# A mixture-of-experts block on one core: turning the Silu products with the matrix engine instead of by DMA transposes

## The chip, the cores and the metric

One core of a Trainium2 chip. The metric is the device time of one execution in microseconds (us); the kernel before has a median of 433.26 us over three runs. TensorE (PE) multiplies, VectorE (DVE) and ScalarE (ACT) do elementwise work, GpSimd (POOL) issues the gathers and scatters, SyncE (SP) issues DMAs.

## The reference

Two steps, each with a residual. Only the second is touched by the change.

```python
x = x + xattn(layernorm(x), ctx, ...)          # 2048 rows of 256, 16 heads, 64 keys
# FFN: 8 experts, inner width I = 704, top 2 of 8 by softmax of the router
gate = silu(xf @ w_gate[e].T)
up   = xf @ w_up[e].T
down = (gate * up) @ w_down[e].T
out  = sum over the two chosen experts of weight * down
x = x + out
```

## The kernel before

The attention stage runs first, then the routing: the 2 x 2048 row-expert pairs are sorted by expert into `TILES` = 39 tiles of 128 slots, each of one expert. `e_reg` holds the expert number of each tile; PE reads it into a register (`expert_of`, L1395) and addresses the weights with it. Everything below is per tile t and runs 39 times, in an order written out by hand per engine; all engines meet only by semaphores.

- POOL: `gather(t)` (L545) fetches 128 rows of the normalised input from HBM into one of ZS = 3 row buffers `z_in`; `add_rows(t)` (L553) adds the weighted result to `out` by an indirect DMA, after the one before it has landed. Gathers stand six tiles ahead of `add_rows` in its program.
- PE: `turn_z(t)` (L1351) transposes the row tile (2 transposes, float32). ACT's `z_high` (L761) and DVE's `z_low` split it into two float16 parts.
- PE: `gate_up(t)` (L1360): four groups c of 6 matmuls of 352 columns; c = 0, 1 are the gate, c = 2, 3 the up products, in four PSUM banks.
- ACT: `act_tile` (L766): two Silu of 352 columns into `gate` (L771), `z_high(t+1)`, and a float16 copy of the products `hid` (L781) into `h_rows`.
- DVE: `hidden(t)` (L1060): two products of 352 columns (L1065) into `hid`; `z_low(t+1)` (L943); `rows_low(t)` (L1077): the low float16 parts (L1080, L1081). The 704 products of a row are 5 chunks of 128 and one of 64; the low part of the last chunk stands in the other half of that chunk.
- SP: a DMA transpose of `h_rows` (L420) into `ht`, two buffers, which lie in `z_s` (even t) and `head_work` (odd t).
- PE: `down(t)` (L1378): 17 matmuls of 256 columns from `ht` (L1387 to L1391) into `ps_y`; the last one, L1391, uses 64 rows of weights and data. `down(t-2)` follows `gate_up(t)` and `turn_z(t+1)` in PE's order, two tiles behind.
- DVE: `weigh(t)` (L1069): the result times the slot's weight (L1074), which `add_rows` waits for.

In the first eight tiles ACT's `down_high` (L758) and DVE's `down_low` (L1086, at the end of a tile's DVE work) also split the down weights of one expert each, and the last expert's gate/up weights are split in tiles 1 to 3. Between `gate_up(1)` and `gate_up(2)` PE multiplies out the map of slot weights into `ps_y` (L1409); DVE copies it (L1107, `w_ready`), and the first `down`, which stands behind `gate_up(2)`, waits for that. ACT and DVE loop over tiles 9 to 36, two in an iteration; PE, SP and POOL are written out.

PE's order from tile 2 on:

```python
gate_up(t, expert_of(t))
turn_z(t + 1)
down(t - 2, t % 2, (t - 2) // 2, expert_of(t - 2))
```

Of the kernel before, what the change touches and what calls it, by code (L numbers as in the profile page):

```python
# [57 lines left out]
LOOPS = (TILES - 3) // 2  # L58
ZS = 3
# [5 lines left out]
EARLY = E  # L65
# [7 lines left out]
def block_kernel(nc, x, ctx_t, mask, wq, wk, wv, wo, w_router, w_gu, w_dn, out):  # L73
    ctx = ExitStack()
    with ctx:
# [53 lines left out]
        def cut(words, region=None):  # L129
# [30 lines left out]
        hid = cut(I, region_b)  # L160
        h_rows = cut(2 * I, region_b).bitcast(F16).rearrange("p (s n) -> p s n", s=2)
# [31 lines left out]
        HP = 2 * IC - 1  # L193
        y_out = xn[:, 0:2]
        ht = [v.bitcast(F16).rearrange("p (c n) -> p c n", c=HP)
              for v in (z_s[:].rearrange("p a n -> p (a n)")[:, 0:I],
                        head_work[:, 0:I])]
# [49 lines left out]
        pg = psum[:, 0:4]  # L247
        ps_y = psum[:, 6]
# [18 lines left out]
        waited = sem("waited")  # L267
# [60 lines left out]
        hhi_ready = sem("hhi_ready")  # L328
        hlo_ready = sem("hlo_ready")
        h_turned = [sem(f"h_turned{i}") for i in range(2)]  # L330
# [93 lines left out]
        def _(pool):  # L424
# [155 lines left out]
            for t in range(ZS):  # L580
                gather(t)
# [3 lines left out]
            for t in range(ZS, ZS + 3):  # L585
                gather(t)
            pool.wait_ge(idx_ready, 2)
            for t in range(TILES):
                if t + ZS + 3 < TILES:
                    gather(t + ZS + 3)  # L590
                add_rows(t)
# [5 lines left out]
        def _(act):  # L597
# [168 lines left out]
            def act_tile(t, s, turn, last=False, prepare=None):  # L766
                for c in range(2):
                    act.wait_ge(gu_prod, 4 * t + c + 1)
                    act.wait_ge(hid_ready, 2 * t + FIRST)
                    act.sem_inc(waited, 1)  # L770
                    act.activation(gate[:, c * CW:(c + 1) * CW], pg[:, c, 0:CW], ACT.Silu,  # L771
                                   scale=inv_tile[:, bass.ds(t, 1)]).then_inc(gate_ready, 1)
                if not last:
                    act.wait_ge(gu_prod, 4 * t + 4)
                    z_high(t + 1)
                if prepare is not None:
                    down_high(prepare)
                act.wait_ge(hid_ready, 2 * t + 2 + FIRST)
                if turn is not None:
                    act.wait_ge(h_turned[s], 16 * turn)  # L780
                act.activation(h_rows[:, s, 0:I], hid, ACT.Copy).then_inc(hhi_ready, 1)  # L781
# [4 lines left out]
            for t in range(EARLY + 1):  # L786
                act_tile(t, t % 2, t // 2 if t > 1 else None, prepare=t if t < EARLY else None)
                if 0 < t <= KC:
                    high(E - 1, t - 1)
            with act.Fori(EARLY // 2, LOOPS) as r:  # L790
                act_tile(2 * r + 1, 1, r)
                act_tile(2 * r + 2, 0, r + 1)
            act_tile(TILES - 2, 1, LOOPS)
            act_tile(TILES - 1, 0, LOOPS + 1, last=True)
# [3 lines left out]
        def _(dve):  # L798
# [261 lines left out]
            def hidden(t):  # L1060
                for c in range(2):
                    dve.wait_ge(gu_prod, 4 * t + 3 + c)
                    dve.wait_ge(gate_ready, 2 * t + c + 1 + FIRST)
                    dve.wait_ge(hlo_ready, t)
                    dve.scalar_tensor_tensor(hid[:, c * CW:(c + 1) * CW], pg[:, 2 + c, 0:CW],  # L1065
                                             uinv_tile[:, bass.ds(t, 1)], gate[:, c * CW:(c + 1) * CW],
                                             ALU.mult, ALU.mult).then_inc(hid_ready, 1)

            def weigh(t, s, turn):  # L1069

                dve.wait_ge(y_prod, t + 1)
                if turn is not None:
                    dve.wait_ge(added[s], 16 * turn)
                dve.tensor_scalar(y_out[:, s], ps_y[:, 0:D], w_slot[:, bass.ds(t, 1)], None, ALU.mult)\  # L1074
                    .then_inc(y_ready, 1)

            def rows_low(t, s):  # L1077
                at_last = (IC - 1) * P
                dve.wait_ge(hhi_ready, t + 1)
                dve.tensor_tensor(h_rows[:, s, I:I + IL], hid[:, at_last:], h_rows[:, s, at_last:I], ALU.subtract)  # L1080
                dve.tensor_tensor(h_rows[:, s, I + IL:], hid[:, 0:at_last], h_rows[:, s, 0:at_last],  # L1081
                                  ALU.subtract).then_inc(hlo_ready, 1)
# [8 lines left out]
            rows_low(0, 0)  # L1091
            down_low(0)

            def dve_tile(t, s, turn, last=False, prepare=None, first=False):
                hidden(t)
                if not last:
                    z_low(t + 1)
                rows_low(t, s)
                if prepare is not None:
                    down_low(prepare)  # L1100
                if not first:
                    weigh(t - 2, s, turn)

            dve_tile(1, 1, None, first=True, prepare=1)
# [15 lines left out]
            for t in range(2, EARLY + 1):  # L1120
                dve_tile(t, t % 2, (t - 2) // 2 if t > 3 else None, prepare=t if t < EARLY else None)
                if t < 2 + KC:
                    low(E - 1, t - 2)
            with dve.Fori(EARLY // 2, LOOPS) as r:
                dve_tile(2 * r + 1, 1, r - 1)
                dve_tile(2 * r + 2, 0, r)
            dve_tile(TILES - 2, 1, LOOPS - 1)
            dve_tile(TILES - 1, 0, LOOPS, last=True)
            weigh(TILES - 2, 1, (TILES - 2) // 2)
            weigh(TILES - 1, 0, (TILES - 1) // 2)  # L1130
# [3 lines left out]
        def _(pe):  # L1134
# [225 lines left out]
            def gate_up(t, e):  # L1360
                pe.wait_ge(zhi_ready, t + 1)
                pe.wait_ge(zlo_ready, t + 1)
                for c in range(4):

# [11 lines left out]
                    last.then_inc(gu_prod, 1)  # L1376

            def down(t, s, turn, e):  # L1378
                pe.wait_ge(h_turned[s], 16 * (turn + 1))
                pe.wait_ge(y_ready, t)  # L1380
                ht_hi, ht_lo = ht[s][:, 0:IC], ht[s][:, IC:]

                def rows(part, c, p=P):
                    return dn[0:p, bass.ds(e, 1), part, c].rearrange("p o n -> p (o n)")
# [9 lines left out]
            def expert_of(t):  # L1394
                return pe.value_load(e_reg[0:1, bass.ds(t, 1)], min_val=0, max_val=E - 1)  # L1395
# [3 lines left out]
            e_first, e_second = expert_of(0), expert_of(1)  # L1399
            pe.wait_ge(lo_done, KC * (E - 1))  # L1400
            gate_up(0, e_first)
            turn_z(1)

            gate_up(1, e_second)
# [18 lines left out]
            for t in range(TILES - 2, TILES):  # L1423
                down(t, t % 2, t // 2, expert_of(t))
# [38 lines left out]
```

## Time and profile before

| | before |
|---|---|
| runs, median (lowest to highest) | 433.26 us (431.89 to 434.73) |
| the profiled execution | 431.43 us |
| its span, first to last instruction | 429.7 us |
| mean granted clock | 0.939 |
| PE busy | 361.6 us, 84% |
| DVE, ACT, POOL busy | 259.2, 210.3, 153.1 us |

The rows further down come from the profile of that execution. Times are from its start. A row of a timeline gives start, duration, engine, line, operation, the names of what is written and read, the count, and in brackets how long the engine had idled and what released it. A duration of several merged instructions runs from the first start to the last end. "issue" is idle time with no wait that the profile shows. PEld is the weight load, which overlaps PE. The clock is a share of TensorE's full 2.4 GHz.

### The profile page before, as it was taken

To read this page: it belongs to the slowest core of one execution; us is meant where nothing else is said; L and a number is where in the kernel's file an instruction comes from. 1 tells how busy PE (TensorE), PEld (TensorE's weight loads), DVE (VectorE), ACT (ScalarE), POOL (GpSimd) and SP (SyncE) were. 2 spreads that over 40 slices of the span, in tenths; PEclk is the share of its full clock that TensorE was granted. 3 is DMA by queue.
4 is the path that set the end of the run, shared out by engine and by line. 5 is a ranking of instruction groups with operands and counts; after the bars stand their busy time and mean duration, and the time that the engine had idled before them with its cause. 6 is when DMAs were issued, how large, how long until landed. Compare 5 with 4: busy or idle time off the path is not lost.

```text
span 429.7 us, 8915 instructions
## 1 busy us (share of the span) xinstructions
PE 361.6 (84%) x2575; PEld 239.3 (56%) x2575; DVE 259.2 (60%) x522; ACT 210.3 (49%) x335; POOL 153.1 (36%) x249
## 2 busy tenths in 40 slices
PE   3799999999784312889999999999999999999960
PEld 2354566645543211467666766777667776677740
DVE  4777565887978778689766444544445444454410
ACT  1267568786664598475563434343343433334300
POOL 7332030040230045924444444344444444442221
PEclk9899999999999555899999999999999999999986
DMA  8996011020111690165458777575555665565620
GB/s 286 424 424 256 2 50 50 0 93 8 49 51 49 244 390 15 38 104 93 86 93 111 117 107 106 83 105 106 104 101 101 104 112 105 99 97 91 93 38 0
DMA packets 73333, 49.29 MB, mean 115 GB/s; under 512 B 58992, under 2 KB 69488, under 8 KB 72272
## 3 DMA queue, kind: packets, MB, share of 16 engines
q1 hardware_dynamic: 65376, 38.80, 34.0%
q0 software_dynamic: 7488, 9.32, 14.2%
q10 hardware_dynamic: 432, 0.66, 0.5%
q8 instruction: 26, 0.43, 0.4%
q14 instruction: 11, 0.09, 0.1%
HBM read 26.31 MB, written 9.31 MB: 83 GB/s over the span
## 4 chain that ended last, share of the span: by engine, by line
PE 72%; DVE 14%; issue 5%; ACT 4%; DMA 2%; POOL 0%; ACTq 0%; DVEq 0%; SPq 0%; POOLq 0%
PE psum L1372 33%; PE psum L1187 5%; PE psum L1387 5%; PE psum L1389 5%; PE psum L1388 5%; PE psum L1172 4%; DVE gu L894 3%; PE psum L1199 3%; PE psum L1228 2%; PE psum L1357 2%; PE psum L1391 2%; PE psum L1241 2%; PE psum L1253 2%; PE psum L1189 1%; DMA z_s<-region_b 1%
## 5 line engine op out<-in xcount | busy, mean ns | idle before, releaser
L1372 PE MATMUL psum<-gu,region_b 128*128 x936 | 148.1, 315 | 7.0 <-DVE region_b L943 2.6
L1372 PEld LDWEIGHTS psum<-gu,region_b 128*128 128x128 f16 x936 | 90.0, 98 | 58.0 <-issue 12.5
L557 POOL DMA_INDIRECT out<-xn,s_idx x39 | 63.0, 1616 | 95.8 <-DVE xn L1074 69.8
L1065 DVE SCALAR_TENSOR_TENSOR region_b<-psum,uinv_tile,region_b 128x352 f32<-128x352 f32 x78 | 44.8, 582 | 77.5 <-PE psum L1372 77.4
L771 ACT ACTIVATE region_b<-psum,inv_tile 128x352 f32<-128x352 f32 x78 | 43.0, 553 | 73.8 <-PE psum L1372 73.8
L548 POOL DMA_INDIRECT region_b<-z_rows,g_idx x39 | 43.0, 1104 | 49.6 <-PE psum L1357 41.9
L763 ACT ACTIVATE region_b<-psum 128x256 f16<-128x256 f32 x39 | 14.9, 383 | 52.0 <-PE psum L1357 52.0
L781 ACT ACTIVATE region_b<-region_b 128x704 f16<-128x704 f32 x39 | 30.7, 788 | 9.9 <-DVE region_b L1065 9.8
L1187 PE MATMUL psum<-region_a 128*128 128x512 f32 x64 | 33.4, 604 | 1.4 <-ACT region_a L642 0.7
L1081 DVE TENSOR_TENSOR region_b<-region_b 128x640 f16<-128x640 f32 x39 | 31.9, 819 | 0.0
L1387 PE MATMUL psum<-region_a,z_s 128*128 x100 | 28.0, 280 | 3.6 <-DMA z_s<-region_b 2.6
L377 POOL TENSOR_SCALAR newton<-mv 128x4 f32<-128x4 f32 x6 | 1.4, 229 | 76.5 <-DVE mv L809 64.3
L1388 PE MATMUL psum<-region_a,z_s 128*128 x100 | 28.0, 280 | 0.0
L1389 PE MATMUL psum<-region_a,z_s 128*128 x100 | 28.0, 280 | 0.0
L697 ACT ACTIVATE gu<-gu,wscale 128x1408 f16<-128x1408 f32 x16 | 23.2, 1463 | 8.3 <-DVE gu L894 8.3
L845 DVE TENSOR_REDUCE mx<-psum 128x8 f32<-128x512 f32 x32 | 21.9, 684 | 8.5 <-PE psum L1189 7.7
L1387 PE MATMUL psum<-region_a,head_work 128*128 x95 | 25.9, 273 | 1.1 <-DVE xn L1074 1.1
L894 DVE SCALAR_TENSOR_TENSOR gu<-gu,wscale 128x1408 f16<-128x1408 f32 x16 | 26.5, 1678 | 0.0
L650 ACT ACTIVATE region_a<-psum 128x512 f32<-128x512 f32 x32 | 18.5, 595 | 15.9 <-PE psum L1199 11.3
L1080 DVE TENSOR_TENSOR region_b<-region_b 128x64 f16<-128x64 f32 x39 | 8.8, 225 | 28.4 <-ACT region_b L781 28.4
L1389 PE MATMUL psum<-region_a,head_work 128*128 x95 | 25.9, 273 | 0.0
L1388 PE MATMUL psum<-region_a,head_work 128*128 x95 | 25.9, 273 | 0.0
(212 smaller groups left out, 574.8 us busy)
## 6 DMA issues: line engine op xcount, KB each, us to landing
gu<-in_w_gu SPq DMA_DIRECT2D x8, 1408.0 KB, 20.2
region_a<-in_w_dn SPq DMA_DIRECT2D x8, 768.0 KB, 9.8
region_b<-in_x SPq DMA_DIRECT2D x4, 512.0 KB, 6.5
out<-region_b SPq DMA_DIRECT2D x4, 512.0 KB, 3.2
z_rows<-z_s SPq DMA_DIRECT2D x4, 512.0 KB, 3.0
region_b<-z_rows,g_idx POOLq DMA_INDIRECT x39, 2.9
out<-xn,s_idx POOLq DMA_INDIRECT x39, 3.9
z_s<-region_b SPq DMA_TRANSPOSE x20, 3.6
```

Of the source, the lines that this page charges most:

```text
L548: pool.indirect_dma_start(out=z_in[:, t % ZS], out_offset=None, in_=z_rows, in_offset=bass.IndirectOffsetOnAxis(ap=g_idx[:, t:t + 1], axis=0),
L557: pool.indirect_dma_start(out=out, out_offset=bass.IndirectOffsetOnAxis(ap=s_idx[:, t:t + 1], axis=0), in_=y_out[:, t % 2], in_offset=None ...
L771: act.activation(gate[:, c * CW:(c + 1) * CW], pg[:, c, 0:CW], ACT.Silu, scale=inv_tile[:, bass.ds(t, 1)]).then_inc(gate_ready, 1)
L781: act.activation(h_rows[:, s, 0:I], hid, ACT.Copy).then_inc(hhi_ready, 1)
L894: dve.scalar_tensor_tensor(gu_k(gu_part(e, 1), half), gu_k(gu_raw(e), half), wscale[:, e:e + 1], gu_k(gu_part(e, 0), half), ALU.mult, ALU. ...
L1065: dve.scalar_tensor_tensor(hid[:, c * CW:(c + 1) * CW], pg[:, 2 + c, 0:CW], uinv_tile[:, bass.ds(t, 1)], gate[:, c * CW:(c + 1) * CW], ALU ...
L1081: dve.tensor_tensor(h_rows[:, s, I + IL:], hid[:, 0:at_last], h_rows[:, s, 0:at_last], ALU.subtract).then_inc(hlo_ready, 1)
L1187: pe.matmul(ps_s[:, c], qt2[:, g % 2, c, j * P:(j + 1) * P], k_block[:, g // GB, c].rearrange("p h k -> p (h k)"), start=True, stop=False)
L1372: last = pe.matmul(pg[:, c, 0:CW], z[:, k], gu[:, bass.ds(e, 1), part, k, c * CW:(c + 1) * CW] .rearrange("p o n -> p (o n)"), start=(k == ...
L1387: pe.matmul(ps_y[:, 0:D], ht_hi[:, c], rows(0, c), start=(c == 0), stop=False)
L1388: pe.matmul(ps_y[:, 0:D], ht_lo[:, c], rows(0, c), start=False, stop=False)
L1389: pe.matmul(ps_y[:, 0:D], ht_hi[:, c], rows(1, c), start=False, stop=False)
```

## The change

- `ht` by DMA transpose goes, with SP's 39 issues, `h_rows` and the semaphores between them. Instead PE transposes the float32 `hid` in six blocks of 128x128 into two PSUM banks (`turn_h`); ACT copies all 768 columns as float16 (`ht_hi`); DVE subtracts to get the low parts (`turned_low`). The last 64 columns of `hid` are computed twice (one more DVE product in `hidden`), so that the last block is whole; the last matmul of `down` then has 128 rows.
- `down(t-1)` instead of `down(t-2)` follows `gate_up(t)` and `turn_z(t+1)`, and `turn_h(t)` comes behind it. `down(0)` and `turn_h(1)` now stand ahead of `gate_up(2)`; `turn_h(0)` stands inside `gate_up(1)`.
- The expert number is read once a tile, between groups 1 and 2 of the `gate_up` before.
- Five row buffers instead of three; gathers stand five tiles ahead.
- ACT and DVE are written out, with no loops.

```diff
-ZS = 3
+ZS = 5
-        h_rows = cut(2 * I, region_b).bitcast(F16).rearrange("p (s n) -> p s n", s=2)
+        hid = cut(IC * P, region_b)
+        ht_hi = cut(IC * P // 2, region_b).bitcast(F16).rearrange("p (c n) -> p c n", c=IC)
+        ht_lo = cut((IC - 1) * P // 2, region_b).bitcast(F16).rearrange("p (c n) -> p c n", c=IC - 1)
+        ps_h = psum[:, 4:6].rearrange("p b n -> p (b n)")
...
-            for t in range(TILES):
-                if t > 1:
-                    sp.wait_ge(y_prod, t - 1)
-                sp.wait_ge(hlo_ready, t + 1)
-                sp.dma_start_transpose(ht[t % 2], h_rows[:, t % 2]).then_inc(h_turned[t % 2], 16)
...
             def act_tile(t):
                 for c in range(2):
                     act.wait_ge(gu_prod, 4 * t + c + 1)
                     act.wait_ge(hid_ready, 2 * t + FIRST)
...
+                act.wait_ge(th_prod, t + 1)
+                act.activation(ht_hi, ps_h[:, 0:IC * P].rearrange("p (c n) -> p c n", c=IC),
+                               ACT.Copy).then_inc(hth_ready, 1)
...
             def hidden(t):
                 for c in range(2):
                     dve.wait_ge(gu_prod, 4 * t + 3 + c)
                     dve.wait_ge(gate_ready, 2 * t + c + 1 + FIRST)
+                    dve.wait_ge(th_prod, t)
                     last = dve.scalar_tensor_tensor(hid[:, c * CW:(c + 1) * CW], ...)
+                    if c == 1:
+                        last = dve.scalar_tensor_tensor(hid[:, I:I + P - IL], pg[:, 3, CW - IL:CW],
+                                                        uinv_tile[:, t:t + 1], gate[:, I - IL:I],
+                                                        ALU.mult, ALU.mult)
+                    last.then_inc(hid_ready, 1)
...
+            def turned_low(t):
+                at_last = (IC - 1) * P
+                dve.wait_ge(hth_ready, t + 1)
+                dve.tensor_tensor(ht_lo.rearrange("p c n -> p (c n)"), ps_h[:, 0:at_last],
+                                  ht_hi[:, 0:IC - 1].rearrange("p c n -> p (c n)"), ALU.subtract)
+                dve.tensor_tensor(ht_hi[IL:, IC - 1], ps_h[IL:, at_last:at_last + P], ht_hi[IL:, IC - 1],
+                                  ALU.subtract).then_inc(htl_ready, 1)
...
             hidden(0)
             z_low(1)
-            rows_low(0, 0)
+            turned_low(0)
             down_low(0)
+            hidden(1)
+            z_low(2)
+            down_low(1)
...
+            weigh(0)
+            turned_low(1)
+            for t in range(2, TILES):
+                hidden(t)
+                if t + 1 < TILES:
+                    z_low(t + 1)
+                if t < E:
+                    down_low(t)
+                weigh(t - 1)
+                turned_low(t)
+                if t < 2 + KC:
+                    low(E - 1, t - 2)
+            weigh(TILES - 1)
...
+            def turn_h(t):
+                pe.wait_ge(hid_ready, 2 * t + 2 + FIRST)
+                pe.wait_ge(hth_ready, t)
+                pe.wait_ge(htl_ready, t)
+                for c in range(IC):
+                    last = pe.transpose(ps_h[:, c * P:(c + 1) * P], hid[:, c * P:(c + 1) * P], ident[:])
+                last.then_inc(th_prod, 1)
...
                 for c in range(4):
+                    if c == 2 and t + 1 < TILES:
+                        e_next = expert_of(t + 1)
+                        if turned is not None:
+                            turn_h(turned)
...
-                pe.matmul(ps_y[:, 0:D], ht_hi[0:IL, IC - 1], rows(1, IC - 1, IL), start=False, stop=True)\
+                pe.matmul(ps_y[:, 0:D], ht_hi[:, IC - 1], rows(1, IC - 1), start=False, stop=True)\
                     .then_inc(y_prod, 1)
...
+            pe.wait_ge(w_ready, 1)
+            pe.wait_ge(dlo_done, 1)
+            down(0, e_of[0])
+            turn_h(1)
             for t in range(2, TILES):
                 if t == E - 1:
                     pe.wait_ge(lo_done, KC * E)
-                gate_up(t, expert_of(t))
-                if t < TILES - 1:
+                e_of.append(gate_up(t, e_of[t]))
+                if t + 1 < TILES:
                     turn_z(t + 1)
-                if t == 2:
-                    pe.wait_ge(w_ready, 1)
-                if t <= EARLY:
-                    pe.wait_ge(dlo_done, t - 1)
-                down(t - 2, t % 2, (t - 2) // 2, expert_of(t - 2))
-            for t in range(TILES - 2, TILES):
-                down(t, t % 2, t // 2, expert_of(t))
+                if t <= E:
+                    pe.wait_ge(dlo_done, t)
+                down(t - 1, e_of[t - 1])
+                turn_h(t)
+            down(TILES - 1, e_of[TILES - 1])
```

## Rows read from the trace of the kernel before

**Rows 1.** The page, 40 slices: busy tenths of PE and its clock.
```profile
PE   3799999999784312889999999999999999999960
PEclk9899999999999555899999999999999999999986
```

**Rows 2.** Busy times by stretch: length, PE, PEld, DVE, ACT, POOL, clock, DMA.
```profile
217.70:313.68 95.98, 94.61 (x688) 67.03 (x689) 49.57 (x100) 38.16 (x66) 43.28 (x33) 1.00 0.68 103
```

**Rows 3.** The chain that ended last: start, duration; tiles 3, 7 and 38.
```profile
192.53 3.75 PE psum L1372 x24
...
217.70 3.75 PE psum L1372 x24
...
403.43 3.77 PE psum L1372 x24
```

**Rows 4.** Timeline of PE, one tile.
```profile
301.68 3.75 PE L1372 MATMUL psum<-gu,region_b 128*128 x24
305.27 0.38 PE L1357 MATMUL psum<-ident,region_b 128*128 128x128 f32 x2
305.49 0.27 PE L1387 MATMUL psum<-region_a,head_work 128*128 x1
...
307.13 0.27 PE L1390 MATMUL psum<-region_a,head_work 128*128 x1
307.33 0.28 PE L1391 MATMUL psum<-region_a,head_work 64*128 x1
307.60 0.62 PE L1372 MATMUL psum<-gu,region_b 128*128 x3
```

**Rows 5.** Waits from 195 us on: total us, times, longest.
```profile
PEld psum L1391 <- issue: 8.2, 38, 0.4
```

**Rows 6.** Timeline of PE in the attention stage.
```profile
61.53 0.60 PE L1199 MATMUL psum<-ident,region_a 128*128 128x128 f32 x4
61.97 1.02 PE L1187 MATMUL psum<-region_a 128*128 128x512 f32 x2
```

**Rows 7.** Groups of instructions: busy us, mean ns | idle before.
```profile
L1081 DVE TENSOR_TENSOR region_b<-region_b 128x640 f16<-128x640 f32 x39 | 31.9, 819 | 0.0
L650 ACT ACTIVATE region_a<-psum 128x512 f32<-128x512 f32 x32 | 18.5, 595 | 15.9 <-PE psum L1199 11.3
L1080 DVE TENSOR_TENSOR region_b<-region_b 128x64 f16<-128x64 f32 x39 | 8.8, 225 | 28.4 <-ACT region_b L781 28.4
...
L1086 DVE SCALAR_TENSOR_TENSOR region_a<-region_a,dscale 128x1536 f16<-128x1536 f32 x6 | 10.9, 1812 | 0.0
```

**Rows 8.** Timeline of the start: gate_up(0), (1), (2), the copy.
```profile
172.79 5.35 PE L1372 MATMUL psum<-gu,region_b 128*128 x24 [1.24 <-DVE region_b L943]
179.51 3.75 PE L1372 MATMUL psum<-gu,region_b 128*128 x24 [1.14 <-ACT region_b L763]
185.32 3.75 PE L1372 MATMUL psum<-gu,region_b 128*128 x24 [0.70 <-DVE region_b L943]
188.75 0.23 DVE L1107 COPY slot_map<-psum 128x80 f32<-128x80 f32 x1
```

**Rows 9.** Timeline of the tail.
```profile
410.27 0.28 PE L1387 MATMUL psum<-region_a,head_work 128*128 x1 [1.12 <-DVE xn L1074]
410.80 1.55 POOL L557 DMA_INDIRECT out<-xn,s_idx  x1 [4.52 <-DVE xn L1074]
412.12 0.28 PE L1391 MATMUL psum<-region_a,head_work 64*128 x1
415.02 0.39 PE L1387 MATMUL psum<-region_a,z_s 128*128 x1 [2.62 <-DMA z_s<-region_b]
415.94 1.55 POOL L557 DMA_INDIRECT out<-xn,s_idx  x1 [3.59 <-DMA out<-xn,s_idx]
418.52 0.28 PE L1391 MATMUL psum<-region_a,z_s 64*128 x1
420.11 1.55 POOL L557 DMA_INDIRECT out<-xn,s_idx  x1 [2.61 <-DVE xn L1074]
```

More of the change, by code:

```diff
@@ L327, in block_kernel @@
         hid_ready = sem("hid_ready")
-        hhi_ready = sem("hhi_ready")
-        hlo_ready = sem("hlo_ready")
-        h_turned = [sem(f"h_turned{i}") for i in range(2)]
+        th_prod = sem("th_prod")
+        hth_ready = sem("hth_ready")
+        htl_ready = sem("htl_ready")
         y_prod = sem("y_prod")
@@ L578, in down_scales @@
                 pool.tensor_scalar(dinv[:], dinv[:], 1.0 / HALF_RANGE, None, ALU.mult).then_inc(dscale_ready, 1)
-            for t in range(ZS):
+            for t in range(3):
                 gather(t)
@@ L584, in _ @@
             weights_in_tiles(1, wlo)
-            for t in range(ZS, ZS + 3):
+            for t in range(3, ZS):
                 gather(t)
@@ L588, in _ @@
             for t in range(TILES):
-                if t + ZS + 3 < TILES:
-                    gather(t + ZS + 3)
+                if t + ZS < TILES:
+                    gather(t + ZS)
                 add_rows(t)
@@ L764, in z_high, with act_tile @@
                                scale=ZSCALE).then_inc(zhi_ready, 1)
-            def act_tile(t, s, turn, last=False, prepare=None):
+            def act_tile(t):
                 for c in range(2):
@@ L769, in act_tile @@
                     act.wait_ge(hid_ready, 2 * t + FIRST)
-                    act.sem_inc(waited, 1)
                     act.activation(gate[:, c * CW:(c + 1) * CW], pg[:, c, 0:CW], ACT.Silu,
-                                   scale=inv_tile[:, bass.ds(t, 1)]).then_inc(gate_ready, 1)
-                if not last:
+                                   scale=inv_tile[:, t:t + 1]).then_inc(gate_ready, 1)
+                if t + 1 < TILES:
                     act.wait_ge(gu_prod, 4 * t + 4)
                     z_high(t + 1)
[L776 to L781, printed above, removed]
+                if t < E:
+                    down_high(t)
+                act.wait_ge(th_prod, t + 1)
+                act.activation(ht_hi, ps_h[:, 0:IC * P].rearrange("p (c n) -> p c n", c=IC),
+                               ACT.Copy).then_inc(hth_ready, 1)
             act.activation(silu_in[:], silu_in[:], ACT.Silu)
@@ L785, in _ @@
             act.wait_ge(route, INV_STEP)
-            for t in range(EARLY + 1):
-                act_tile(t, t % 2, t // 2 if t > 1 else None, prepare=t if t < EARLY else None)
+            for t in range(TILES):
+                act_tile(t)
                 if 0 < t <= KC:
                     high(E - 1, t - 1)
[L790 to L794, printed above, removed]
         @block.vector
@@ L1063, in hidden @@
                     dve.wait_ge(gate_ready, 2 * t + c + 1 + FIRST)
[L1064 to L1069, printed above, removed]
+                    dve.wait_ge(th_prod, t)
+                    last = dve.scalar_tensor_tensor(hid[:, c * CW:(c + 1) * CW], pg[:, 2 + c, 0:CW],
+                                                    uinv_tile[:, t:t + 1], gate[:, c * CW:(c + 1) * CW],
+                                                    ALU.mult, ALU.mult)
@@ L1071, in weigh @@
+                    if c == 1:
+                        last = dve.scalar_tensor_tensor(hid[:, I:I + P - IL], pg[:, 3, CW - IL:CW],
+                                                        uinv_tile[:, t:t + 1], gate[:, I - IL:I],
+                                                        ALU.mult, ALU.mult)
+                    last.then_inc(hid_ready, 1)
+            def weigh(t):
                 dve.wait_ge(y_prod, t + 1)
-                if turn is not None:
-                    dve.wait_ge(added[s], 16 * turn)
@@ L1074, in weigh @@
-                dve.tensor_scalar(y_out[:, s], ps_y[:, 0:D], w_slot[:, bass.ds(t, 1)], None, ALU.mult)\
+                if t > 1:
+                    dve.wait_ge(added[t % 2], 16 * (t // 2))
+                dve.tensor_scalar(y_out[:, t % 2], ps_y[:, 0:D], w_slot[:, t:t + 1], None, ALU.mult)\
                     .then_inc(y_ready, 1)
-            def rows_low(t, s):
+            def turned_low(t):
                 at_last = (IC - 1) * P
[L1079 to L1082, printed above, removed]
+                dve.wait_ge(hth_ready, t + 1)
[3 more added lines that the diff above has]
+                                  ALU.subtract).then_inc(htl_ready, 1)
@@ L1090, in _ @@
             z_low(1)
-            rows_low(0, 0)
+            turned_low(0)
             down_low(0)
[L1094 to L1104, printed above, removed]
+            hidden(1)
+            z_low(2)
+            down_low(1)
             dve.wait_ge(w_map_prod, 1)
@@ L1118, in _ @@
             dve.wait_ge(w_ready, 3)
-            for t in range(2, EARLY + 1):
-                dve_tile(t, t % 2, (t - 2) // 2 if t > 3 else None, prepare=t if t < EARLY else None)
+            weigh(0)
[4 more added lines that the diff above has]
+                    z_low(t + 1)
+                if t < E:
+                    down_low(t)
+                weigh(t - 1)
+                turned_low(t)
                 if t < 2 + KC:
                     low(E - 1, t - 2)
[L1124 to L1130, printed above, removed]
+            weigh(TILES - 1)
         @block.tensor
@@ L1376, in gate_up, with down, rows @@
                     last.then_inc(gu_prod, 1)
-            def down(t, s, turn, e):
-                pe.wait_ge(h_turned[s], 16 * (turn + 1))
+                return e_next
+            def down(t, e):
+                pe.wait_ge(hth_ready, t + 1)
+                pe.wait_ge(htl_ready, t + 1)
                 pe.wait_ge(y_ready, t)
-                ht_hi, ht_lo = ht[s][:, 0:IC], ht[s][:, IC:]
-                def rows(part, c, p=P):
-                    return dn[0:p, bass.ds(e, 1), part, c].rearrange("p o n -> p (o n)")
+                def rows(part, c):
+                    return dn[:, bass.ds(e, 1), part, c].rearrange("p o n -> p (o n)")
                 for c in range(IC - 1):
```

23 lines of the change are left out of this document (9 added, 14 removed).

## The prediction

> **What bounds the kernel now.** I read the page's slices first [rows 1]. PE is at nine tenths or more in nearly every slice of the second half, and its granted clock is 0.9 or more there; it fell only in slices 14 to 16, which are the routing stage ahead, and in the last. Then the busy times by stretch [rows 2]: from 217.70 to 313.68 us PE is busy 94.61 of 95.98 us at clock 1.00, while DVE has 49.57, POOL 43.28 and ACT 38.16. Everything the change does to those three must get past a PE with nothing to spare.
>
> The chain of waits [rows 3] sets the scale: gate_up(3) starts at 192.53, gate_up(7) at 217.70, gate_up(38), the last, at 403.43. So 31 tiles take 185.73 us, 5.99 us each, and the four before them 25.17, that is 1.2 us more than at this pace. One tile of PE in order of time [rows 4]: gate_up starts at 301.68, its 24 matmuls take 3.59 to the first row transpose at 305.27, the two transposes of `turn_z` 0.22, the 15 matmuls up to L1390 1.64 (0.109 each), and then the spacing breaks: L1391, the one with 64 rows of weights, starts 0.20 after L1390, and the next gate_up 0.27 after that. With every start 0.109 apart the tile would be 3.59 + 0.22 + 17 x 0.109 = 5.66. So 5.99 - 5.66 = 0.33 us a tile is PE not packed, 0.09 before L1391 and 0.24 on average after it. The wait list shows the same place: weight loads of L1391 sat idle "issue" 38 times, and no semaphore is named [rows 5].
>
> **The change part by part.**
>
> *Six transposes a tile.* PE now turns the float32 products, 6 of 128x128 in `turn_h`. The same operation stands in the attention stage: four L1199 transposes from 61.53 until L1187 starts at 61.97, 0.11 each at full clock [rows 6]; the two of `turn_z` give 0.11 too. So 6 x 0.109 = +0.654 a tile, on the PE queue, with nothing to hide behind: PE is the bound. Bounds from the nearest rows: below, 0.055, half of what 256 float16 columns of `down` cost [rows 4], if 128 float32 columns streamed as fast; above, 0.27, the whole record with nothing overlapping; so 0.33 to 1.6 a tile. I keep 0.654, as four in a row is nearly this case.
>
> Four transposes last 0.60 from first start to last end while their starts take 0.44 in all, so one record lasts 0.27 and the starts are 0.11 apart [rows 6]. The Trainium skill ("TensorE: Matmul & The Clock Gate", Part 4: PE-mode transpose) prices one in a kernel's context at about 275 ns; the trace agrees with that as a duration only. As a price per transpose it would make 6 x 0.275 = 1.65 a tile, an estimate that would put the sum some 35 us higher.
>
> *The 64-row matmul goes.* The last chunk is padded to 128 rows. Both breaks of spacing lie at its two sides, at L1390 to L1391 (0.09 over 0.109) and at L1391 to the next gate_up (0.16 over in this tile, 0.24 on average). Gain between 0.09 (only the first is the change of row count) and 0.33 (both whole). I take 0.29: this tile's 0.16 and the average of 0.24 differ for a reason that no row names, and a little may stay.
>
> *One expert load instead of two.* The one ahead of `down` costs nothing now: L1387 starts 0.22 after the first of two transposes, no gap [rows 4]. The new place, in mid gate_up, has 12 queued matmuls of 0.15 behind which it hides. If that cover failed it would cost what the unexplained break costs, 0.24 a tile. I take 0.
>
> *Added work on DVE and ACT.* DVE: an extra 64-column product in `hidden` (0.22, by L1080's 64 columns; at most L1081's 0.82), and `turned_low` from PSUM instead of `rows_low`: 0.82 by L1081 plus some 0.25 for 128 columns. ACT: one copy of 768 columns from PSUM instead of 704 from SBUF: at most 1.5 times L650's 0.595 for 512, so 0.85 to 0.89 [rows 7]. Against a PE tile of about 6.35 starting at G: products done G+4.7, `turn_h` wants them after `down`, G+5.66 (0.95 spare); `turn_h` ends G+6.35, the copy G+7.35, `turned_low` G+8.5, and its `down` comes at G+10.15 (1.6 spare). `weigh(t-1)` stands ahead of `turned_low` on DVE but its `down` ended at G+5.7. Both engines stay hidden: 0. Unrolling their loops and ZS 3 to 5: both sides of zero, hidden by the same slack; gathers run four tiles ahead. The 39 DMA transposes leave SP's queue; they were hidden except at the end.
>
> Steady sum: +0.654 - 0.29 = **+0.364 a tile**, 6.355. Over 31 tiles +11.3. Over tiles 3 to 6, where `down_low` (L1086, 1.81) and the last `low` passes load DVE, 4 x 0.364 = 1.5, less 0.2 of their old breaks: +1.3.
>
> *The start.* Here the new order puts `down(0)` ahead of gate_up(2), and PE waits for w_ready. Now DVE reaches that copy (L1107) at 188.75, while PE runs gate_up(2) from 185.32 [rows 8]. New: gate_up(1) starts at about 179.7 (179.51 now, plus the extra product ahead of its `z_low`), `turn_h(0)` in its middle ends at 182.2, ACT copies until 183.3, `turned_low(0)` until 184.35, then `down_low(0)` 186.1, `hidden(1)` 187.3, `z_low(2)` 187.7, `down_low(1)` 189.5, the copy 189.7. Behind this wait on PE are `down(0)`, `turn_h(1)` and gate_up(2). PE has finished gate_up(1), `turn_z(2)` and the map matmuls at about 185.6, and stands 4.2 us. Will the clock fall? In the tail PE stands from 412.4 to 415.02, and `down(38)` then takes 415.02 to 418.52 = 3.50 against 1.85 for `down(37)`, 410.27 to 412.12: the 1.2 GHz level after 2.6 idle [rows 9]. So +1.65 for `down(0)` and 0.25 of `turn_h(1)`, +1.9; between 0, if it stays, and 1.6 more, as gate_up(0) took 5.35 against 3.75 [rows 8]. `down(0)` 189.8 to 191.7, `turn_h(1)` 192.35, with the clock 194.3 = gate_up(2); plus 3.81 + 1.85 + 0.65 gives gate_up(3) at 200.6, against 192.53: **+8.1** (between +4, a shorter DVE queue and no clock loss, and +10). It now includes `down(1)` and two turnings that before came later; the tail pays that back.
>
> *The tail.* From gate_up(38)'s start the old kernel needs 429.7 - 403.43 = 26.3: `down(36)`, `down(37)`, a DMA transpose that releases PE only at 415.02, a slow `down(38)`, and the scatter at 420.11, 9.6 before the end [rows 9]. New, from G: `down(37)` ends 5.66, `turn_h(38)` 6.3, ACT 7.35, DVE 8.4, `down(38)` 10.35, `weigh` 11.0, POOL 11.8. But the scatter of tile 37 starts at 7.15, and the two scatters at 410.80 and 415.94 are 5.14 apart with a wait for the DMA, so 12.3 + 9.6 = 21.9: **-4.4** (-2.6 if the clock falls in the 2.2 us wait; -5 at most).
>
> Sum: 11.3 + 1.3 + 8.1 - 4.4 = **+16.3**. The profiled execution took 431.43 (span 429.7, 1.7 around it): 447.7. The median of the runs is 1.8 above it; I take **448.5** for the median.
>
> **The rivals.**
> *The breaks are not the row count* (chance 0.12). For: the second one varies, and gate_up begins with an expert load, which stays once a tile. Against: the first break is exactly at the 64-row load, 38 times. All 0.33 stays instead of 0.04: 35 x 0.29 = +10, 458.5.
> *DVE or ACT comes late* (0.06). For: the chain PE, ACT, DVE, PE closes once a tile. Against: 0.95 and 1.6 us spare. If the products come 1.25 late, 0.3 beyond the slack, 35 x 0.3 = +10.5: 459.
> *Transposes cost the clock* (0.02). If PE fell to 1.2 GHz for each tile's eight transposes, 8 x 0.109 x 39 = +34: 482. Against: clock 0.9 to 1.0 in slices with four or eight in a row [rows 1, 6]. The Trainium skill (same page and section) has it that transpose mode does not count as busy for the clock.
> *The other side: the six transposes cost next to nothing* (0.08), because PE takes them in the drain that the 64-row matmul and the tile boundary leave. For: 0.33 idle a tile stands exactly there. Against: the four at 61.53 cost 0.11 each. At 0.02 each, 0.12: the steady part becomes 35 x (0.12 - 0.33) = -7.4, with +8.1 - 4.4 the total is -3.7: 428 to 430. It decides from 0.055 each (0.33 a tile), where the steady part is zero and the time is +3.7, within 1%.
>
> **How the numbers follow.** Forecast 0.72, rivals 0.12, 0.06, 0.02, 0.08. About 1% (4.3 us) is what a measurement of this kernel tells from no change. Forecast's own range: start +4 instead of +8.1, no remaining break (-1.4), gives 443; `turn_h` at 0.14 each (+6.5) gives 455. The range for 8 in 10 takes most of the first rival: 441.5 to 457.5. Slower by over 1% (above 437.6): 0.92; the other side's 0.08 splits 0.05 within 1% and 0.03 faster.
>
> **What would show it.** Starts of `turn_h` 0.109 apart; the last `down` matmul 0.109 after its neighbour and the next PE operation 0.109 after it; gate_up starts 6.32 to 6.4 apart; PE idle some 4 us around 186 to 190 with a clock drop behind it; no idle PE between expert load and the third group of gate_up; the tail 22 us from the last gate_up. The forecast is wrong if the tile is under 6.1 or over 6.5, or if gate_up(2) starts before 190.

## The result, and the profile after

| | before | after |
|---|---|---|
| runs, median (lowest to highest) | 433.36 us (431.89 to 434.73) | 446.72 us (445.52 to 448.59) |
| ratio to before, 95% interval | | 1.0313 (1.0263 to 1.0362) |
| the profiled execution, its span | 431.43 us, 429.7 us | 445.52 us, 443.8 us |

The changed kernel is 3.1% slower, 13.4 us. The spans of the profiled executions differ by 14.1 us, and the traces say where.

The slices of PE and its clock on the page of the changed kernel, for [rows 1]:

```profile
PE   3879999999783214689999999999999999999980
PEclk9999999999997555989999999999999999999996
```

Busy times by stretch, with the columns of [rows 2]:

```profile
217.70:313.68 95.98, 95.98 (x749) 74.89 (x748) 55.56 (x111) 39.27 (x64) 41.27 (x32) 1.00 0.26 41
```

The records of PE now leave no idle time in this stretch: 95.98 of 95.98 us. DMA's share fell from 0.68 to 0.26, as the transposes left it; where PE is the bound, that brings no time.

The starts of gate_up(3), gate_up(7) and gate_up(38) in the timeline of PE, for [rows 3], and the copy ahead of the first `down` with what follows it, for [rows 8]:

```profile
190.18 0.23 DVE L1086 COPY slot_map<-psum 128x80 f32<-128x80 f32 x1
190.55 0.38 PE L1385 MATMUL psum<-region_a,region_b 128*128 x1 [4.52 <-DVE slot_map L1086]
190.73 0.42 PE L1386 MATMUL psum<-region_a,region_b 128*128 x1
190.94 0.42 PE L1387 MATMUL psum<-region_a,region_b 128*128 x1
...
194.08 0.82 PE L1349 MATMUL psum<-ident,region_b 128*128 128x128 f32 x6
194.74 3.74 PE L1369 MATMUL psum<-gu,region_b 128*128 x24
...
201.05 3.74 PE L1369 MATMUL psum<-gu,region_b 128*128 x24
...
226.84 3.74 PE L1369 MATMUL psum<-gu,region_b 128*128 x24
...
422.43 3.74 PE L1369 MATMUL psum<-gu,region_b 128*128 x24
```

This splits the 14.1 us:
- up to gate_up(3): 201.05 against 192.53, +8.5. PE stood 4.52 us for the weight map, and the starts behind it are 0.21 apart, the 1.2 GHz level. Of the 8.5, 0.36 lies ahead of gate_up(0) (173.15 against 172.79) and is not shown to be the change's: in the fourteen profiled executions of this document gate_up(0) starts anywhere from 172.73 to 176.25;
- gate_up(3) to (7): 25.79 against 25.17, +0.6;
- the 31 tiles from there: 195.59 against 185.73, +9.9, so 6.309 us a tile instead of 5.991;
- from the last gate_up to the end: 443.8 - 422.43 = 21.4 against 26.3, -4.9.

One boundary between tiles, for [rows 4] (L1388 and L1389 are the last two matmuls of `down`, L1349 is `turn_h`):

```profile
301.68 0.27 PE L1388 MATMUL psum<-region_a,region_b 128*128 x1
...
301.79 0.27 PE L1389 MATMUL psum<-region_a,region_b 128*128 x1
...
301.90 0.82 PE L1349 MATMUL psum<-ident,region_b 128*128 128x128 f32 x6
...
302.55 3.74 PE L1369 MATMUL psum<-gu,region_b 128*128 x24
```

The last matmul starts 0.11 after its neighbour, the transposes 0.11 after that, and six of them take 0.65 until gate_up. Both breaks of [rows 4] are gone. ACT's copy of 768 columns (L768) lasts 0.81, DVE's extra product (L1052) 0.28, and neither makes PE wait.

In the tail the last `down` follows 2.2 us of idle PE and runs at full clock here:

```profile
429.33 1.55 POOL L547 DMA_INDIRECT out<-xn,s_idx  x1 [4.54 <-DVE xn L1061]
...
430.89 0.28 PE L1385 MATMUL psum<-region_a,region_b 128*128 x1 [2.21 <-DVE region_b L1069]
...
432.65 0.27 PE L1389 MATMUL psum<-region_a,region_b 128*128 x1
...
434.22 1.55 POOL L547 DMA_INDIRECT out<-xn,s_idx  x1 [3.34 <-DVE xn L1061]
```

### The profile page after: what moved, and what is told of

Read it like the earlier page. It is cut to its first block, busy times and chain, and to the rows that moved or that the text cites. A ratio compares the mean times of both kernels' runs of the same rounds, so it can differ in the third digit from the quotient of the medians.

```text
span 443.8 us, 8803 instructions
## 1 busy us (share of the span) xinstructions
PE 376.3 (85%) x2809; PEld 267.1 (60%) x2809; DVE 276.5 (62%) x561; ACT 211.7 (48%) x335; POOL 151.4 (34%) x249
## 4 chain that ended last, share of the span: by engine, by line
PE 75%; DVE 12%; issue 5%; ACT 3%; DMA 2%; POOL 1%; ACTq 0%; POOLq 0%; DVEq 0%
PE psum L1369 31%; PE psum L1349 6%; PE psum L1385 5%; PE psum L1168 5%; PE psum L1386 5%; PE psum L1387 5%; PE psum L1180 3%; DVE gu L877 2%; PE psum L1153 2%; PE psum L1338 2%; PE psum L1209 2%; PE psum L1222 2%; PE psum L1234 2%; DMA region_a<-in_wv 1%; PE psum L1170 1%
## 5 line engine op out<-in xcount | busy, mean ns | idle before, releaser
L1369 PEld LDWEIGHTS psum<-gu,region_b 128*128 128x128 f16 x936 | 92.0, 98 | 48.7 <-issue 3.1
L547 POOL DMA_INDIRECT out<-xn,s_idx x39 | 61.8, 1585 | 145.4 <-DVE xn L1061 136.4
L768 ACT ACTIVATE region_b<-psum 128x768 f16<-128x768 f32 x39 | 31.6, 810 | 78.2 <-PE psum L1349 78.2
L1385 PE MATMUL psum<-region_a,region_b 128*128 x195 | 53.9, 276 | 6.7 <-DVE slot_map L1086 4.5
L1067 DVE TENSOR_TENSOR region_b<-psum,region_b 128x640 f16<-128x640 f32 x39 | 32.1, 823 | 36.2 <-ACT region_b L768 36.2
L1387 PE MATMUL psum<-region_a,region_b 128*128 x195 | 53.9, 276 | 0.0
L1386 PE MATMUL psum<-region_a,region_b 128*128 x195 | 53.9, 276 | 0.0
L1061 DVE TENSOR_SCALAR xn<-psum,w_slot 128x256 f32<-128x256 f32 x39 | 18.8, 483 | 34.4 <-PE psum L1389 34.4
L1349 PE MATMUL psum<-ident,region_b 128*128 128x128 f32 x234 | 32.0, 273 | 0.1
L1349 PEld LDWEIGHTS psum<-ident,region_b 128*128 128x128 f32 x234 | 26.8, 141 | 1.2 <-DVE region_b L1052 0.7
L640 ACT ACTIVATE region_a<-psum 128x512 f32<-128x512 f32 x32 | 18.5, 595 | 15.9 <-PE psum L1180 11.3
L1385 PEld LDWEIGHTS psum<-region_a,region_b 128*128 128x128 f16 x195 | 19.3, 99 | 9.1 <-issue 7.1
```

Of the source, the lines that this page charges most:

```text
L547: pool.indirect_dma_start(out=out, out_offset=bass.IndirectOffsetOnAxis(ap=s_idx[:, t:t + 1], axis=0), in_=y_out[:, t % 2], in_offset=None ...
L1067: dve.tensor_tensor(ht_lo.rearrange("p c n -> p (c n)"), ps_h[:, 0:at_last], ht_hi[:, 0:IC - 1].rearrange("p c n -> p (c n)"), ALU.subtract)
L1349: last = pe.transpose(ps_h[:, c * P:(c + 1) * P], hid[:, c * P:(c + 1) * P], ident[:])
L1369: last = pe.matmul(pg[:, c, 0:CW], z[:, k], gu[:, bass.ds(e, 1), part, k, c * CW:(c + 1) * CW] .rearrange("p o n -> p (o n)"), start=(k == ...
L1385: pe.matmul(ps_y[:, 0:D], ht_hi[:, c], rows(0, c), start=(c == 0), stop=False)
L1386: pe.matmul(ps_y[:, 0:D], ht_lo[:, c], rows(0, c), start=False, stop=False)
```

## The experiments

"A tile" below is the distance of gate_up starts over the last 31 tiles in the timeline of the run's PE: 5.991 before, 6.309 after. It is an average: the first of these tiles can be longer than the rest, and where that matters the average over the last 26 tiles stands beside it. Ratios are to the kernel before, run on the same chip in the same job; its medians there were 433.41, 432.04 and 431.96 us for the three jobs. A difference of less than about 1.5 us between the medians of two of these kernels is not resolved. Line numbers shift a little with each edit.

**128 rows in the kernel before.**

```diff
-                pe.matmul(ps_y[:, 0:D], ht_hi[0:IL, IC - 1], rows(1, IC - 1, IL), start=False, stop=True)\
+                pe.matmul(ps_y[:, 0:D], ht_hi[:, IC - 1], rows(1, IC - 1), start=False, stop=True)\
```

> The kernel before with one edit: the last matmul of a tile's down product uses 128 rows of weights and data instead of 64. By my theory both breaks of PE's even spacing (0.09 us ahead of that matmul, 0.24 on average behind it) belong to the change of row count, and a tile goes from 5.99 to 5.66 us: 39 x 0.33 = 12.9 us less, about 420.5 us. By the rival that only the first break is the row count and the second is the expert load or the start of a tile: 39 x 0.09 = 3.5 us less, about 430. If neither is: 433.

Measured: 432.58 us, ratio 1.0005 (0.9974 to 1.0036); a tile 5.985. Neither theory: no change at all. The timeline of its PE shows that the edit did its work and something else took the time back:

```profile
313.32 0.27 PE L1390 MATMUL psum<-region_a,z_s 128*128 x1
...
313.43 0.27 PE L1391 MATMUL psum<-region_a,z_s 128*128 x1
...
313.88 3.75 PE L1372 MATMUL psum<-gu,region_b 128*128 x24 [0.18 <-issue]
```

L1391 is 0.11 behind L1390 now, but gate_up starts 0.45 behind L1391, not 0.11. So something else holds a tile just under 5.99 us, a second limit, and the profile calls it "issue": PE stands with no wait that is seen.

**64 rows in the changed kernel.**

```diff
-                pe.matmul(ps_y[:, 0:D], ht_hi[:, IC - 1], rows(1, IC - 1), start=False, stop=True)\
+                pe.matmul(ps_y[:, 0:D], ht_hi[0:IL, IC - 1], rows(1, IC - 1)[0:IL], start=False, stop=True)\
```

> The changed kernel with one edit: the last matmul of down uses 64 rows again. By my theory the breaks come back, +0.33 a tile, 39 x 0.33 = +12.9 us, about 459.6 us; here the operation behind it is the first transpose of the products and no expert load stands at a tile's boundary, so if the second break belonged to the load the loss is 39 x 0.09 = 3.5 us, about 450.

Measured: 455.75 us, ratio 1.0543 (1.0486 to 1.0599); a tile 6.562, +0.253.

```profile
298.11 0.27 PE L1388 MATMUL psum<-region_a,region_b 128*128 x1
298.31 0.28 PE L1389 MATMUL psum<-region_a,region_b 64*128 x1
298.52 0.87 PE L1349 MATMUL psum<-ident,region_b 128*128 128x128 f32 x6
299.23 3.74 PE L1369 MATMUL psum<-gu,region_b 128*128 x24
```

Where PE is packed the row count costs 0.20 ahead and 0.21 behind instead of 0.11 each, and 0.71 instead of 0.65 for the transposes: 0.25 in all, 39 x 0.253 = 9.9 us. Both sides of the 64-row matmul belong to it, as I had read, but it is 0.25 and not 0.33. The median rose by 455.75 - 446.72 = 9.0 us.

**Twelve transposes a tile.**

```diff
-                for c in range(IC):
+                for c in [*range(IC), *range(IC)]:
                     last = pe.transpose(ps_h[:, c * P:(c + 1) * P], hid[:, c * P:(c + 1) * P], ident[:])
```

> The changed kernel with the six transposes of the products done twice a tile, the same results written again. By my theory PE is the bound and each costs 0.109 us at full clock: 39 x 6 x 0.109 = 25.5 us more, about 472 us, tiles 6.96 us apart, clock 1.00. If they were partly hidden in gaps of PE: well under 25. If transposing cost the clock, more than 35 us and granted clocks under 1.00 in the steady stretch.

Measured: 473.45 us, ratio 1.0936 (1.0874 to 1.0998); 26.7 us more than the changed kernel, a tile 6.964, +0.655 = 6 x 0.109. Here twelve in a row take 301.48 to 302.79; the last line has the busy times of the stretch, as in [rows 2]:

```profile
301.48 1.47 PE L1349 MATMUL psum<-ident,region_b 128*128 128x128 f32 x12
302.79 3.74 PE L1369 MATMUL psum<-gu,region_b 128*128 x24
...
217.70:313.68 95.98, 95.98 (x759) 76.64 (x757) 52.02 (x101) 36.67 (x59) 36.97 (x28) 1.00 0.22 38
```

The price is 0.109 each and the clock stays at 1.00 with fourteen transposes in a tile of 7 us. The Trainium skill ("TensorE: Matmul & The Clock Gate", Part 4: PE-mode transpose) says that transposing does not engage the full clock; among matmuls, as here, it does not lower it either.

**Two expert loads in the changed kernel.**

```diff
-                down(t - 1, e_of[t - 1])
+                down(t - 1, expert_of(t - 1))
```

> The changed kernel with a second load of the expert number ahead of each down product, where the kernel before had one. By my theory it is hidden behind queued matmuls: 0 us, 446.7. If a load stalls PE by as much as the unexplained break, 38 x 0.24 = +9 us, about 456.

Measured: 447.44 us, ratio 1.0316 (1.0259 to 1.0374); a tile 6.309, the same. Hidden, at this pace; one of the two loads stands in mid gate_up here, not at the tile's start as in the kernel before.

**One expert load in the kernel before, with 128 rows.** The second limit had to be found. The loads, the DMA transposes, the loops and the semaphores' chains were all open.

```diff
-                    if c < 2:
+                    if c == 2 and t + 1 < TILES:
+                        e_of.append(expert_of(t + 1))
+                    if c < 2:
...
-                gate_up(t, expert_of(t))
+                gate_up(t, e_of[t])
...
-                down(t - 2, t % 2, (t - 2) // 2, expert_of(t - 2))
+                down(t - 2, t % 2, (t - 2) // 2, e_of[t - 2])
...
-                pe.matmul(ps_y[:, 0:D], ht_hi[0:IL, IC - 1], rows(1, IC - 1, IL), start=False, stop=True)\
+                pe.matmul(ps_y[:, 0:D], ht_hi[:, IC - 1], rows(1, IC - 1), start=False, stop=True)\
```

> The kernel before with the 128-row last matmul and with one load of the expert number a tile, taken in the middle of the gate_up before, as the changed kernel has it. With 128 rows alone the even spacing came back at the last matmul, but PE then stood as much longer ahead of gate_up (0.43 us from the last down matmul to gate_up instead of 0.11) and the time did not move, so something that the profile does not show sets 5.98 us a tile. Theory A: it is PE's own issuing, held up by the two loads; with one load PE packs at 5.66 us a tile and the time falls by 39 x 0.33 = 12.9 us to about 420.5. Theory B: it is not the loads but the DMA transposes, the loops of ACT and DVE or a chain over the semaphores: no change, 433.

Measured: **421.12 us**, ratio 0.9752 (0.9701 to 0.9804); a tile 5.673, packed:

```profile
304.06 0.27 PE L1394 MATMUL psum<-region_a,head_work 128*128 x1
304.17 0.27 PE L1395 MATMUL psum<-region_a,head_work 128*128 x1
304.28 3.00 PE L1376 MATMUL psum<-gu,region_b 128*128 x19
```

Theory A holds: with one load, in mid gate_up, the second limit is gone. DMA transposes, loops and three row buffers are all still in this kernel, so none of them alone makes it; whether the two loads would cost as much without them was not run. This kernel is 2.5% faster than the kernel before and beats the changed one by 25.6 us. Over its last 26 tiles a tile is 5.654, and the changed kernel's 6.309 is that plus 0.655.

Not all of the 11 us is spacing. The 31 tiles give 31 x 0.318 = 9.9. The stretch from the last gate_up to the end gives 1.7 more in the profiled execution, 24.6 against 26.3: the last `down` waits 1.04 instead of 2.62 for its DMA transpose and keeps the full clock. The other kernel with the old loads (128 rows alone) has 26.1 there, and the other three with changed loads 24.7, 25.5 and 24.7; why the transpose lands sooner is not shown.

```profile
404.64 0.28 PE L1391 MATMUL psum<-region_a,z_s 128*128 x1 [1.04 <-DMA z_s<-region_b]
```

**One expert load, 64 rows kept.** The edit above without its last two lines.

```diff
+                    if c == 2 and t + 1 < TILES:
+                        e_of.append(expert_of(t + 1))
```

> The kernel before with one load of the expert number a tile, in mid gate_up, and the 64-row matmul kept. The 64-row matmul costs 0.25 us a tile where nothing else holds PE (6.562 against 6.309 in the changed kernel), so the tile should be 5.67 + 0.25 = 5.92 instead of 5.99: 39 x 0.07 = 2.7 us less, about 430. Each edit alone is then worth almost nothing and both together 11. If the two costs simply add, one load alone would bring 11 - 0 = 11, about 421.

Measured: 426.22 us, ratio 0.9863 (0.9843 to 0.9882); a tile 5.873, with 0.20 and 0.22 at the two sides of L1395:

```profile
308.52 0.27 PE L1394 MATMUL psum<-region_a,head_work 128*128 x1
308.72 0.28 PE L1395 MATMUL psum<-region_a,head_work 64*128 x1
308.94 3.75 PE L1376 MATMUL psum<-gu,region_b 128*128 x24
```

So in this kernel the row count costs 5.873 - 5.673 = 0.20 a tile, a little less than the 0.25 that I had carried over, and the loads cost 5.991 - 5.873 = 0.12 while the 64-row matmul is there and 5.985 - 5.673 = 0.31 when it is not. The two limits overlap; they don't add.

**Two loads, both in mid gate_up.** This kernel and the next also have the 128-row matmul, as in the first experiment; those two lines are left out of the diffs.

```diff
+                    if c == 2 and t + 1 < TILES:
+                        e_of.append(expert_of(t + 1))
+                    if c == 2 and t > 1:
+                        e_back[t - 2] = expert_of(t - 2)
...
-                down(t - 2, t % 2, (t - 2) // 2, expert_of(t - 2))
+                down(t - 2, t % 2, (t - 2) // 2, e_back[t - 2])
```

> As the kernel before with the 128-row last matmul, and still two loads of the expert number a tile, but both in the middle of gate_up instead of at the tile's start and ahead of down. If the number of loads sets 5.98 us a tile: still 433. If it is their place (behind matmuls that run 0.109 us apart, which PE uses up while the load is under way): about 420.5, as with one load. If neither, 433, and the kernel with one load will be at 433 as well.

Measured: 424.88 us, ratio 0.9827 (0.9798 to 0.9857); a tile 5.729. Most of the cost is place, not number: 0.26 of the 0.31 us goes by moving them, and 0.06 is left against one load. Half of that is in the first of the 31 tiles; over the last 26 it is 5.680 against 5.654.

**One load, at the tile's start.**

```diff
+                e_of.append(expert_of(t))
-                gate_up(t, expert_of(t))
+                gate_up(t, e_of[t])
...
-                down(t - 2, t % 2, (t - 2) // 2, expert_of(t - 2))
+                down(t - 2, t % 2, (t - 2) // 2, e_of[t - 2])
```

> The kernel before with 128 rows and one load a tile, placed ahead of gate_up, where it stood; down uses the number kept from two tiles before. If the load at the tile's start, behind matmuls 0.109 us apart, is what holds PE: still 5.98 us a tile, 432 to 433. If it is the load ahead of down: 5.67, 421. If both cost a share: between.

Measured: 422.15 us, ratio 0.9772 (0.9742 to 0.9803); a tile 5.687, and 5.654 over the last 26, the same as with the load in mid gate_up. So the load at the tile's start is harmless by itself. Two explanations are left: the pair, one load ahead of `down` and one behind it with only the 17 short matmuls of `down` between them, or the load ahead of `down` by itself, for which the expectation above also gives 421. A load ahead of `down` alone was not run in this kernel, so these two are not told apart.

**The load at the tile's start in the changed kernel.**

```diff
-                        e_next = expert_of(t + 1)
...
-                e_of.append(gate_up(t, e_of[t]))
+                e_of.append(expert_of(t))
+                gate_up(t, e_of[t])
```

> The changed kernel with its one load moved from mid gate_up to ahead of gate_up. If a load needs more queued PE work ahead of it than down and the six transposes give in their 0.109 us steps, PE stands at each tile: up to 0.3 us a tile, about 458. If the cost in the kernel before came from two loads close together, 0: 446.7.

Measured: 446.74 us, ratio 1.0353 (1.0322 to 1.0384); a tile 6.309. Nothing: in the changed kernel the place of its one load doesn't matter.

**Three row buffers in the changed kernel.**

```diff
-ZS = 5
+ZS = 3
```

> The changed kernel with three row buffers instead of five. Gathers then run three tiles ahead. My theory: 0, 446.7, tiles 6.31 apart. Rival: the gathers, behind the scatters on POOL, come late and PE waits at turn_z: more than 1% slower.

Measured: 446.54 us, ratio 1.0329 (1.0307 to 1.0352); a tile 6.309. The two further buffers bring nothing.

**The start: `down_low(1)` later.**

```diff
             hidden(1)
             z_low(2)
-            down_low(1)
...
             weigh(0)
+            down_low(1)
             turned_low(1)
```

> The changed kernel with down_low(1) on DVE moved behind weigh(0), so that the copy of the weight map, on which down(0) waits, comes 1.8 us sooner. PE stood 4.5 us there and the clock fell after it. My theory: the wait is DVE's program order, so down(0) starts 1.8 us sooner at least, -1.8 us, 444.9; if the clock stays up, as after 1.4 us idle in the kernel before but not as after 2.6, another 1.9 us less, about 443. Rival: the time comes back two tiles later, where down_low(1) is waited for: 446.7.

Measured: 442.16 us, ratio 1.0227 (1.02 to 1.0254), 4.6 us less than the changed kernel. The profiled execution was the slowest of its five runs (444.28 us); its gate_up(0) starts late, at 175.97. From gate_up(0) to gate_up(2) it takes 193.50 - 175.97 = 17.5 us, the changed kernel 194.74 - 173.15 = 21.6. Of this gain 0.5 lies ahead of gate_up(1), which the edit does not touch; from gate_up(1) to (2) it is 10.9 against 14.5. PE stands 2.63 us instead of 4.52 and the clock stays up:

```profile
190.61 0.23 DVE L1085 COPY slot_map<-psum 128x80 f32<-128x80 f32 x1
...
190.99 0.28 PE L1385 MATMUL psum<-region_a,region_b 128*128 x1 [2.63 <-DVE slot_map L1085]
...
192.74 0.27 PE L1389 MATMUL psum<-region_a,region_b 128*128 x1
```

**The start: PE kept busy.** The matmuls write a bank that nobody reads then; the results are not used.

```diff
             last.then_inc(w_map_prod, 1)
+            pe.wait_ge(hth_ready, 1)
+            pe.wait_ge(htl_ready, 1)
+            for i in range(38):
+                pe.matmul(psum[:, 5, 256:512], ones16[:], gu[:, 0, 0, 0, 0:D], start=True, stop=True)
             pe.wait_ge(w_ready, 1)
```

> The changed kernel with 38 matmuls of 256 columns, whose result nobody reads, on PE between the weight map and the wait of down(0), about 4.1 of the 4.5 us that PE stands there. If the idle wait is what takes the clock, down(0) runs at full clock and the time falls by 1.9 us, 444.8, with down(0) taking 1.85 instead of 3.4 us. If the clock falls for another reason: 446.7 and slow starts of 0.21 us again.

Measured: 445.36 us, ratio 1.0325 (1.0276 to 1.0374). In the trace the cause is plain: same copy, same wait, no slow clock behind it, and gate_up(2) at 192.88 instead of 194.74.

```profile
185.68 4.32 PE L1410 MATMUL psum<-gu,ones 128*128 128x256 f16 x38
190.37 0.28 PE L1385 MATMUL psum<-region_a,region_b 128*128 x1 [0.38 <-DVE slot_map L1086]
...
192.12 0.27 PE L1389 MATMUL psum<-region_a,region_b 128*128 x1
```

`down(0)` takes 1.75 from first to last start instead of 3.38. In the medians the gain is 1.4 us, with runs from 445.0 to 448.67, and is not resolved. In this profiled execution the clock fell in the tail instead, after 2.21 us idle, and the stretch from the last gate_up to the end took 22.9 us where the changed kernel's took 21.4.

## Why the prediction was right, and where a step was not

The forecast was 448.5 us, 441.5 to 457.5, slower; 446.72 was measured. On spans the sum was +16.3 and the trace has +14.1.

- *Six transposes*, +0.654 a tile: right. They take 0.65 in the trace, and six more cost 0.655. Taken as a price, the 275 ns of the Trainium skill ("TensorE: Matmul & The Clock Gate", Part 4: PE-mode transpose) would be far off: it is the length of one record here, 0.27, and not the distance of starts, 0.109.
- *The breaks*, -0.29: they vanished whole, 0.33. The size was close, but the cause was half wrong, as the next point says, and the 64-row matmul taken out alone gives 0.01. The tile came out at 6.309 against 6.355, so 31 tiles cost +9.9 and not +11.3; that is the larger part of the miss. The sum had 0.04 left over for "a reason that no row names".
- *One expert load: "I take 0"*: this step failed. In the kernel before, the two loads held a tile to 5.98 us, and the row count alone changes nothing there (ratio 1.0005). I put the whole of the second break on the 64-row matmul, which carries 0.10 of it at L1391; another 0.12 on average came from the loads, and with one load the tiles no longer vary (5.86 to 5.87 from gate_up(9) on). The rival "the breaks are not the row count" had named the expert load; it was wrong in that all 0.33 would stay, for none stayed.
- The sum survived, and in part by luck. It booked a gain of two edits to one of them, and both edits are in the change. The changed kernel also needs 6.31 us of PE work a tile, above the 5.98, and a second load ahead of `down` costs nothing there. Its other load stood in mid gate_up, though; the old pair of places was not run in the changed kernel.
- The parts of the steady tile do not add one by one. In the kernel before, 128 rows alone give 0.01, one load alone gives 0.12, both give 0.32. The transposes do add: 6.309 is 5.654, the packed tile of the kernel before, plus 0.655. So the rival in which they fill idle PE got nothing.
- *DVE and ACT hidden, buffers and loops 0*: right for the first two. PE shows no idle time in the steady stretch, ACT's copy was priced 0.85 and took 0.81, the extra product 0.22 and took 0.28. Five buffers against three: 0. That the loops cost nothing is not shown by an edit of its own; the kernel of 5.673 us a tile still has them, so they don't hold it at that pace.
- *The start*, +8.1: measured +8.5, 0.36 of it ahead of gate_up(0), where executions differ by up to 3.5 us, so the nearness of the two figures is partly chance. The wait was 4.52 us for a predicted 4.2, the clock fell as said and cost 1.7 for a predicted 1.9 (190.55 to 194.74 against 190.37 to 192.88 with PE kept busy), and gate_up(2) came at 194.74 for 194.3. DVE's order is the cause (`down_low(1)` moved: -4.6 us).
- *Tiles 3 to 6*, +1.3: measured +0.6. The old kernel's own breaks are larger there than the 0.2 that I gave back.
- *The tail*, -4.4: measured -4.9. The scatter of the last tile started 434.22 - 422.43 = 11.8 after gate_up(38), just as `weigh` let it, and not at 12.3: the scatter ahead of it had started at 429.33, and it did not have to wait for that one 4.9 us later. The sum took it that the clock would stay up in the 2.2 us wait. It did in this execution, but among the changed kernel and its seven variants it fell there in two.
- The median: the sum gave 447.7 for the profiled execution. With the 1.8 by which the median before lies above its own, that makes 449.5; I took 448.5, with no reason given. The profiled execution of the changed kernel lies 1.2 below its median, so the sum was 2.2 too high on spans while the forecast was 1.8 too high on medians.

## What to carry to other kernels

Where PE bounds the kernel, count what is added to its queue by the distance of starts, not by the length of a record, and fix the small stalls first: here one padded matmul and one load of a register less give -2.5% while everything else stays, and the transposes that came with them in the changed kernel cost more than they gave. A stall that "issue" names can have two causes, one under the other; taking one away then shows little or nothing, and only both together, or each alone in a kernel without the other, tell their prices. Before a wait is moved ahead on the bounding engine, write out the program order of the engine that ends it, and add what the clock costs behind it.

## What the runs showed of the hardware that I had not expected

- Two loads of a register from memory on PE, one ahead of `down` and one behind it, hold a tile of 43 matmuls and transposes to 5.98 us; both in mid gate_up (5.729) do not, nor does one alone, in mid gate_up (5.673) or behind `down` (5.687). One ahead of `down` alone was not run. How PE's own issuing spends that time is not in the trace, so the mechanism inside stays open.
- A single matmul of 64 rows among those of 128 costs 0.20 us of even spacing at full clock (5.873 against 5.673), half on each side, though it uses only half the rows.
- After 2.2 to 2.8 us of idle PE the clock sometimes fell and sometimes didn't. In the tail of the kernel before it fell after 2.62, and with 128 rows after 2.77. In the tail of the changed kernel and its seven variants, after 2.21 or 2.22, it fell in two (64 rows; PE kept busy) and stayed in six. At the start it stayed after 2.63 (late split) and fell after 4.52 in all six kernels that have that wait. Where it fell, the 17 matmuls of the `down` behind the wait took 3.2 to 3.5 us from first to last start instead of 1.75 to 1.86, so some 1.4 to 1.7 us hang on this each time.
